# Routed experts: plain indexed copies to one DRAM row per token and choice, summed at the end, in place of indexed adds

**Profiler page.** How to read it: one execution, slowest core, us unless ns; L and a number is a source line. 1 busy time by engine, 2 the same in 40 slices (tenths; PEclk the granted TensorE clock), 3 DMA queues, 4 the chain that set the end, 5 groups by cost and what they waited for, 6 DMA issues and landing times.

```text
span 1870.7 us, 32747 instructions
## 1 busy us (share of the span) xinstructions
PE 1686.0 (90%) x10642; PEld 1191.9 (64%) x10642; DVE 1254.1 (67%) x3893; ACT 1078.5 (58%) x2877; POOL 1030.6 (55%) x1309
## 2 busy tenths in 40 slices
PE   6998899778888899999999999999999965999993
PEld 3666788633333477777777777777777754555552
DVE  5767534488878688888888878877877768222221
ACT  5443433456676667776767677676776742444441
POOL 7997002213222166666666566666666624688883
PEclk9998999879989999999999999999999977999997
DMA  5000000000020010000000000000000045455556
GB/s 171 1 1 2 1 1 1 0 1 1 1 63 18 1 57 18 18 10 18 18 18 10 30 18 14 14 18 29 9 30 9 2 159 180 72 83 83 84 83 173
DMA packets 80998, 71.17 MB, mean 38 GB/s; under 512 B 26433, under 2 KB 77761, under 8 KB 80833
## 3 DMA queue, kind: packets, MB, share of 16 engines
q1 hardware_dynamic: 65472, 48.09, 8.1%
q0 software_dynamic: 15360, 20.98, 7.0%
HBM read 49.92 MB, written 19.14 MB: 37 GB/s over the span
## 4 chain that ended last, share of the span: by engine, by line
PE 53%; DVE 22%; ACT 13%; issue 7%; POOL 3%; DMA 1%; SPq 0%; POOLq 0%; DVEq 0%; ACTq 0%
PE banks L2103 5%; PE banks L2115 4%; PE banks L2083 4%; PE banks L2324 4%; PE banks L2124 3%; DVE wide_x L1277 3%; PE banks L2246 3%; DVE con L1306 3%; PE banks L1900 2%; DVE wugT L1240 2%; PE banks L2156 2%; POOL wdT L863 2%; ACT wide_q L1653 2%; PE banks L2342 2%; PE banks L2173 2%
## 5 line engine op out<-in xcount | busy, mean ns | idle before, releaser
L2083 PE MATMUL banks<-wide_k,wide_q 128*128 128x512 f32 (+3 forms) x1024 | 289.0, 364 | 4.1 <-DVE con L1240 3.4
L783 POOL TENSOR_TENSOR wugT<-wugT,con 128x512 f32<-128x512 f32 (+1 forms) x256 | 233.1, 935 | 6.4 <-DVE con L1212 6.3
L1661 ACT ACTIVATE wugT<-wugT,con 128x512 f32<-128x512 f32 (+1 forms) x256 | 170.3, 666 | 104.3 <-DVE con L1240 103.2
L794 POOL TENSOR_TENSOR attn<-attn 128x320 f32<-128x320 f32 x128 | 112.1, 876 | 184.5 <-DVE attn L1200 184.4
L2083 PEld LDWEIGHTS banks<-wide_k,wide_q 128*128 128x128 f32 x1024 | 165.0, 189 | 47.7 <-issue 26.9
L1240 DVE CUSTOM_DVE_ANT_0 wugT<-banks,wide_mask 128x512 f32<-128x512 f32 (+1 forms) x256 | 157.2, 614 | 52.7 <-PE banks L2083 50.8
L1306 DVE TENSOR_REDUCE con<-banks 128x1 f32<-128x512 f32 x256 | 163.5, 680 | 34.1 <-PE banks L2186 33.8
L2115 PE MATMUL banks<-attn_turned,attn 128*64 128x256 f32 x1280 | 173.2, 392 | 0.0
L1480 DVE TENSOR_TENSOR late<-late,banks 128x256 f32<-128x256 f32 x80 | 33.7, 421 | 194.2 <-ACT late L1809 191.4
L1277 DVE TENSOR_TENSOR wide_x<-attn,wide_x 128x256 fp32r<-128x256 f32 (+1 forms) x256 | 142.5, 595 | 26.6 <-ACT wide_x L1697 26.6
L2324 PE MATMUL banks<-w,late 128*128 x320 | 156.0, 610 | 2.5 <-ACT late L1799 1.8
(11 more groups left out here) (326 smaller groups left out, 4337.5 us busy)
## 6 DMA issues: line engine op xcount, KB each, us to landing
w_stage<-in_L_ffn_wq_dram SPq DMA_DIRECT2D x32, 256.0 KB, 2.5
w<-in_L_ffn_w_dram SPq DMA_DIRECT2D x32, 256.0 KB, 6.1
late<-in_L_ffn_w_dram SPq DMA_DIRECT2D x16, 256.0 KB, 6.2
x<-in_L_attn_x_dram SPq DMA_DIRECT2D x4, 512.0 KB, 8.1
wo_sb<-in_L_ffn_wo_dram SPq DMA_DIRECT2D x1, 2048.0 KB, 8.1
w_stage<-in_L_ffn_wk_dram SPq DMA_DIRECT2D x32, 64.0 KB, 2.4
w_stage<-in_L_ffn_wv_dram SPq DMA_DIRECT2D x32, 64.0 KB, 2.2
y_rows<-x SPq DMA_DIRECT2D x1, 2048.0 KB, 7.7
```

The lines of the kernel that those rows point to most:

```text
L783: nc.gpsimd.tensor_tensor(p, p, rinv[:, m:m + 1].to_broadcast([P, n]), ALU.mult).then_inc(at.sem["norm"], 1)
L1661: nc.scalar.activation(at.prob(m)[:, 0:n], at.prob(m)[:, 0:n], ACT.Exp, bias=negmax[:, m:m + 1], scale=-1.0, accum_out=rowsum[:, m:m + 1]) ...
L2083: ins = nc.tensor.matmul(sbank[:, 0:keys], wide_q[:, side, i, qcols], wide_k[side][:, w, 0:keys], start=(w == 0), stop=(w == 1))
```

**Old kernel.**

- median of three runs: 1870.3 us (1868.88 to 1870.75)
- profiled execution: 1872.59 us, span 1870.7 us
- TensorE busy: 1686.0 us, 90%
- VectorE, ScalarE, GpSimd busy: 67%, 58%, 55%
- mean granted TensorE clock: 0.961 of full speed
- expert loop, first w1/w3 product to last w2 product: 1588.96 to 1840.91 us, 80 tiles
- last scaled result (line 1816) ends: 1842.27 us

**Computes.**

```python
logits = h @ wg                      # (tokens, 16)
gates, chosen = top_k(logits, 4); gates = softmax(gates)
out = x + sum over the 4 choices k of gates[k] * ((silu(h @ w1[e]) * (h @ w3[e])) @ w2[e]),  e = chosen[k]
```

**Patch.** Each pair of token and choice gets a DRAM row of its own, number 4 x token + choice, so GpSimd copies result rows by index instead of adding them; ScalarE therefore scales the one-hots by four numbers a token (four instructions in place of one). The gather rows are worked out from these by a division. `x` and `xn` stay in SBUF and are added there before the loop. At the end all four rows of each token come back into the space of the expert weights; GpSimd adds choices 2 and 3, VectorE adds choices 0 and 1 and that pair to `x`. VectorE signals the gather rows before it makes the second half of the tile owners. There are 79 tiles, and each of the last six scatters waits for the scatter just before it.

```diff
-TILES = B * S * TOPK // P + E
+TILES = B * S * TOPK // P + E - 1
...
-        y_rows = [nc.dram_tensor(f"y_rows{i}", (B * S + P, D), F32).ap() for i in range(2)]
+        y_rows = nc.dram_tensor("y_rows", (B * S * TOPK + P, D), F32).ap()
+        y_back = w13[:].rearrange("p e c i d -> p (e c i d)").rearrange("p (t k d) -> p t k d", t=NT, k=TOPK)
...
-            sync.wait_ge(n1["y"], TB * B)
-            store_sum(0, x)
...
-            sync.wait_ge(a2.sem["yb"], 2 * TB * ROUNDS)
-            store_sum(1, xn)
...
-            sync.wait_ge(m5["y_in"], 64)
             for i in range(2):
-                sync.wait_ge(added[i], 8 * TILES)
+                sync.wait_ge(added[i], 16 * len(range(i, TILES, 2)))
             for b in range(B):
-                for i, to in enumerate((x, xn)):
-                    sync.dma_start(to[:, TB * b:TB * b + TB, :], rows(y_rows[i], b)).then_inc(ld_x[b], 16)
+                sync.dma_start(y_back[:, TB * b:TB * b + TB].rearrange("p t k d -> p t (k d)"),
+                               y_rows[S * TOPK * b:S * TOPK * b + S * TOPK, :].rearrange("(t p k) d -> p t (k d)", p=P, k=TOPK)
+                               ).then_inc(ld_x[b], 16)
...
             for j in range(6):
                 fetch(j)
-            pool.wait_ge(m5["y_in"], 64)
+            pool.wait_ge(m5["idx"], 2)
             for j in range(TILES):
                 if j + 6 < TILES:
                     fetch(j + 6)
                 pool.wait_ge(m5["y"], j + 1)
                 if j >= 2:
                     pool.wait_ge(added[j % 2], 16 * (j // 2))
-                nc.gpsimd.indirect_dma_start(y_rows[j % 2], bass.IndirectOffsetOnAxis(ap=scatter_at[:, j:j + 1], axis=0),
-                                             m_y[:, j % 4, :], None, compute_op=ALU.add).then_inc(added[j % 2], 16)
+                if j + 6 >= TILES:
+                    pool.wait_ge(added[(j - 1) % 2], 16 * ((j - 1) // 2 + 1))
+                nc.gpsimd.indirect_dma_start(y_rows, bass.IndirectOffsetOnAxis(ap=scatter_at[:, j:j + 1], axis=0),
+                                             m_y[:, j % 4, :], None).then_inc(added[j % 2], 16)
+            for b in range(B):
+                rows = slice(TB * b, TB * b + TB)
+                pool.wait_ge(ld_x[b], 32)
+                nc.gpsimd.tensor_tensor(y_back[:, rows, 2], y_back[:, rows, 2], y_back[:, rows, 3], ALU.add).then_inc(m5["pair"], 1)
...
+            owners(slice(0, TILES // 2), span)
             v.wait_ge(m5["hot"], NT)
             owner, owner_gate = bank[7][:, 0:TILES], bank[7][:, TILES:2 * TILES]
-            vch.inc(nc.vector.tensor_scalar(gather_at[:], owner, -1.0, 0.0, ALU.add, ALU.max))
+            step(nc.vector.tensor_scalar(first_of, owner, -1.0, 0.0, ALU.add, ALU.max))
+            step(nc.vector.tensor_scalar(first_of, first_of, 1.0 / TOPK, 0.5 / TOPK - 0.5, ALU.mult, ALU.add))
+            nc.vector.tensor_scalar(gather_at[:], first_of, float(3 << 22), float(3 << 22), ALU.add, ALU.subtract
+                                    ).then_inc(m5["idx"], 1)
             step(nc.vector.tensor_scalar(pad, owner, 0.0, trash[:, 0:1], ALU.is_equal, ALU.mult))
             vch.inc(nc.vector.tensor_copy(g_slot, owner_gate))
             step(nc.vector.scalar_tensor_tensor(scatter_at[:], owner, -1.0, pad, ALU.add, ALU.add))
-            v.sem_inc(m5["idx"], 1)
+            owners(slice(TILES // 2, TILES), weighed.rearrange("p u k w j -> p (u k w j)"))
+            nc.vector.tensor_scalar(expert_of[:], tile_owner, -1.0, None, ALU.add).then_inc(m5["idx"], 1)
+            for b in range(B):
+                rows = slice(TB * b, TB * b + TB)
+                vch.inc(nc.vector.tensor_tensor(x[:, rows, :], x[:, rows, :], xn[:, rows, :], ALU.add))
+            vch.wait(v)
...
             for b in range(B):
-                v.wait_ge(ld_x[b], 48)
+                v.wait_ge(ld_x[b], 32)
                 rows = slice(TB * b, TB * b + TB)
-                nc.vector.tensor_tensor(x[:, rows, :], x[:, rows, :], xn[:, rows, :], ALU.add).then_inc(m5["sum"], 1)
+                for k in range(2):
+                    step(nc.vector.tensor_tensor(x[:, rows, :], x[:, rows, :], y_back[:, rows, k], ALU.add))
+                v.wait_ge(m5["pair"], b + 1)
+                nc.vector.tensor_tensor(x[:, rows, :], x[:, rows, :], y_back[:, rows, 2], ALU.add).then_inc(m5["sum"], 1)
...
-                nc.scalar.activation(weighed[:, t % 4, :, 0, :], tile_hot[:, t % 4], ACT.Copy, scale=token[:, t:t + 1]
-                                     ).then_inc(m5["tok"], 1)
+                for k in range(TOPK):
+                    ins = nc.scalar.activation(weighed[:, t % 4, k, 0, :], tile_hot[:, t % 4, k, :], ACT.Copy, scale=token[:, t, k:k + 1])
+                ins.then_inc(m5["tok"], 1)
...
-            pe.wait_ge(m5["idx"], 1)
             turned(0)
             experts = {}
+            pe.wait_ge(m5["idx"], 2)
```

More of the change, by code:

```diff
@@ L526, in two_layers @@
         m_y = xnT[:].rearrange("p c n -> p (c n)").rearrange("p (u d) -> p u d", d=D)
-        hot = Region(sb("routes", [P, 7 * NT * E + 2 * NT * 8 + 4 * NT * TOPK + 6 * E + NT + 2 * TILES]))
+        hot = Region(sb("routes", [P, 7 * NT * E + 2 * NT * 8 + 4 * NT * TOPK + 6 * E + NT * TOPK + 4 * TILES]))
         gate = hot.take(NT, E)
@@ L540, in two_layers @@
         tiles, base, sum_a, sum_b, limit, trash = (hot.take(E) for _ in range(6))
-        token = hot.take(NT)
+        token = hot.take(NT, TOPK)
         pad = hot.take(TILES)
+        tile_owner = hot.take(TILES)
+        first_of = hot.take(TILES)
         g_slot = hot.take(TILES)
@@ L547, in two_layers @@
         h_rows = nc.dram_tensor("h_rows", (B * S, D), F32).ap()
-        y_rows = [nc.dram_tensor(f"y_rows{i}", (B * S + P, D), F32).ap() for i in range(2)]
+        y_rows = nc.dram_tensor("y_rows", (B * S * TOPK + P, D), F32).ap()
+        y_back = w13[:].rearrange("p e c i d -> p (e c i d)").rearrange("p (t k d) -> p t k d", t=NT, k=TOPK)
         m5 = {n: sem("m5_" + n) for n in ("hT_ps", "hT_sb", "lg_ps", "exp", "shift", "sel", "rank", "row", "tile", "tok", "gat", "hot",
-                                          "idx", "h_in", "y_in", "xT_ps", "xT", "u_ps", "s", "a", "aT_ps", "aT", "y_ps", "y",
+                                          "idx", "h_in", "pair", "xT_ps", "xT", "u_ps", "s", "a", "aT_ps", "aT", "y_ps", "y",
                                           "sum")}
@@ L685, in _ @@
                 load_group(n)
-            def store_sum(i, src):
-                sync.dma_start(y_rows[i][0:B * S, :].rearrange("(t p) d -> p t d", p=P), src[:]).then_inc(m5["y_in"], 16)
-                sync.dma_start(y_rows[i][B * S:B * S + P, :], src[:, 0, :]).then_inc(m5["y_in"], 16)
-            sync.wait_ge(n1["y"], TB * B)
-            store_sum(0, x)
             for n in range(4, ROUNDS):
@@ L1382, in _ @@
             vch.inc(nc.vector.tensor_scalar(limit, ramp[:, 0:E], float(P), None, ALU.mult))
-            vch.inc(nc.vector.tensor_scalar(token, ramp[:, 0:NT], float(P), const("left"), ALU.mult, ALU.subtract))
-            step(nc.vector.tensor_scalar(trash[:, 0:1], const("left"), -1.0, float(B * S + P), ALU.mult, ALU.add))
+            step(nc.vector.tensor_scalar(token[:, :, 0], ramp[:, 0:NT], float(P), const("left"), ALU.mult, ALU.subtract))
+            for k in reversed(range(TOPK)):
+                vch.inc(nc.vector.tensor_scalar(token[:, :, k], token[:, :, 0], float(TOPK), float(k + 1 - TOPK), ALU.mult, ALU.add))
+            step(nc.vector.tensor_scalar(trash[:, 0:1], const("left"), -1.0, float(B * S * TOPK + P), ALU.mult, ALU.add))
             v.wait_ge(m5["hT_ps"], DC * B)
@@ L1459, in _, with owners @@
             span = match.rearrange("p t k e -> p (t k e)")
[L1460 to L1466, removed]
+            def owners(cols_, at):
+                n = cols_.stop - cols_.start
+                cmp = at[:, 0:n * E].rearrange("p (j e) -> p j e", e=E)
+                step(nc.vector.tensor_tensor(cmp, sum_a[:, None, :].to_broadcast([P, n, E]),
+                                             ramp[:, cols_].unsqueeze(2).to_broadcast([P, n, E]), ALU.is_le))
+                step(nc.vector.tensor_reduce(tile_owner[:, cols_], cmp, AX, ALU.add))
+            owners(slice(0, TILES // 2), span)
             v.wait_ge(m5["hot"], NT)
             owner, owner_gate = bank[7][:, 0:TILES], bank[7][:, TILES:2 * TILES]
-            vch.inc(nc.vector.tensor_scalar(gather_at[:], owner, -1.0, 0.0, ALU.add, ALU.max))
+            step(nc.vector.tensor_scalar(first_of, owner, -1.0, 0.0, ALU.add, ALU.max))
+            step(nc.vector.tensor_scalar(first_of, first_of, 1.0 / TOPK, 0.5 / TOPK - 0.5, ALU.mult, ALU.add))
+            nc.vector.tensor_scalar(gather_at[:], first_of, float(3 << 22), float(3 << 22), ALU.add, ALU.subtract
+                                    ).then_inc(m5["idx"], 1)
             step(nc.vector.tensor_scalar(pad, owner, 0.0, trash[:, 0:1], ALU.is_equal, ALU.mult))
```

**Forecast.** It took VectorE to bound the path to the first gather, TensorE the loop, and the exposed tail to decide: -2 - 3.1 + 3 + 9 + 2.5 = +9.4 us, forecast 1879.5 us, 1871 to 1888; slower 0.82, faster 0.11.

**Effect.** Run time stayed within half a per cent, up by 0.39%.

The changed kernel takes 1877.53 us (median of 6 runs, 1874.21 to 1880.0) against 1870.01 us (median of 6); the ratio is 1.0039, 95% interval 1.0029 to 1.0049: slower by about 7 us, inside the range that was forecast. The profiled execution took 1877.54 us.

A forecast was written before the change was run, and what follows sets the result against it.

The forecast's parts named there:

- the loop: Expert loop, TensorE busy all the time: a tile takes about 3.1 us, so one tile fewer brings 3.1 us.
- the last scatters: Tail: last six copies queue every 3.7 us, each landing in 2.9 us; last landing 10.7 us after last result, 3 more.
- the sums behind the return: Kernel end: three VectorE adds of 1.23 us instead of one behind the last piece, 2.5 us more.
- The bytes: Return after the last scatter: 8.4 MB instead of 4.2 at 360 to 390 GB/s, plus 2 us start: 9 us more.
- Cheaper scatters bring nothing inside the loop: Expert loop: TensorE is busy all the time at full clock, so cheaper scatters gain nothing there.
- The earlier row numbers: Before the first gather, on VectorE: one half of the tile owners and the scatter rows move behind the fetches, saving 2 us.

**Why the kernel became slower, and where the prediction was right.**

**The main cause is the return of the results: twice the bytes, and more sums behind them.** From the landing of the last scatter to the end the changed kernel takes 34.3 us, the kernel before 21.1: 13.2 us more. With only two of each token's four rows read back and added, the changed kernel took 1864.03 us and beat the kernel before (ratio 0.9959, 0.9946 to 0.9971), with everything else of the change in place. The prediction named this cause, the direction and nearly the size: its sum was +9.4 us, the ratio gives about 7 and the trace 6.8. That the sum came so near is in part luck, since errors cancelled: the loop (-3.1 forecast, -4.8 measured) and the last scatters (+3, +0.7) came out 4.0 us better than forecast, the sums behind the return (+2.5, +4.6) 2.1 us worse.

**The bytes were sized right.** The prediction took 8.4 MB at 360 to 390 GB/s plus 2 us of start, 9 us more than before; the last quarter came back 23.8 us after the last scatter, against 15.2, so 8.6 us more.

**The sums behind the last quarter were under-sized: 2.5 us forecast, 4.6 us measured.** The prediction priced them at 1.23 us each, VectorE's time alone. Beside a GpSimd sum one takes 3.25 us, so a quarter's three sums take 5.8 us in place of 3.7, while a quarter lands about every 5.3 us: the sums run late, and when the last quarter is there VectorE has another 3.5 us of the third to do. From that landing to the end of the last sum the changed kernel takes 7.2 us, the kernel before 1.25; the store behind it took 3.3 us in place of 4.6, which gives 1.3 us back and was not looked into. With all four sums on VectorE they take 1.24 us each, beside the same transfers, so GpSimd holds VectorE up and the transfers do not. The timeline of the changed kernel shows turns: the GpSimd sum that started at 1848.58 us ends at 1851.95, and the VectorE sum that started at 1849.79 us ends 1.1 us after that. GpSimd waits as well: its sum that came behind a VectorE sum took 3.37 us (at 1848.58), one that came first 2.43 (at 1864.42). The Trainium skill, "SBUF — State Buffer", section "Who interferes with whom", says that a VectorE instruction with two SBUF inputs contends with a GpSimd instruction that reads SBUF, that the ports they share are an exclusive lock, and that the order of issue decides which of the two blocks; the trace agrees, with these 3.25 us against 1.23 and 3.37 against 2.43.

**Transfer and sums run side by side at nearly the same length, so neither alone gives the loss back.** Half the bytes with the sums unchanged took 1875.27 us; all the bytes with GpSimd's sums moved to VectorE took 1876.3 us; half the bytes with two sums a quarter, both on VectorE, took 1864.03 us, against 1877.53 for the changed kernel. In the traces the 34.3 us of return become 31.3, 31.6 and 19.1 us. The first two gains are small beside the spread of the runs (ratios to the kernel before 1.0024 and 1.003 against 1.0039, with intervals that overlap), so that they are gains at all rests on the traces too.

**"Cheaper scatters bring nothing inside the loop" was wrong.** The prediction read TensorE's 100% busy between 1600 and 1700 us as the limit of the whole loop. GpSimd was slower: a gather of 0.99 us, an adding scatter of 1.58 us and 0.30 us of issue at each are 3.17 us a tile, more than the 3.06 us that TensorE needs. GpSimd showed only 80% busy because those gaps are not busy time. The chain of waits of the kernel before (start us, us, what) shows where this came out:

```profile
1691.21 0.88 PE banks L2342 x4
...
1692.90 0.60 POOL y_rows L877
...
1701.12 0.99 POOL wdT L863
...
1812.26 3.66 DMA wdT<-h_rows,gather_at
...
1815.96 0.44 PE banks L2308 x2
```

Up to 1692 us the chain runs on TensorE, while the lead of six gathered tiles lasts; from there to 1812 us, about half the loop, it runs on GpSimd's gathers and scatters, and it comes back to TensorE by a late gather. At 0.11 us for each of the 38 tiles or so of that stretch, that is about 4 us. With adds replaced by copies and nothing else, the kernel before took 1861.35 us (ratio 0.995), and from first gather to last result 254.1 us in place of 257.9. In the changed kernel that stretch shrinks by 4.8 us: 3.06 for the tile left out and about 4 for the scatters, less 2.3 that the start of the loop lost (last section).

**The earlier row numbers gave 2.4 us for a forecast of 2.** The first products then lost about 2.3 us at a lower clock, so on balance this part brought nothing; that the earlier start is what kept the clock low is not shown.

**The wait of the last six scatters was over-sized: +3 us forecast, +0.7 us measured.** The prediction let a copy land like the gather, in 2.9 us; it lands in 2.38 us, so the six start 3.1 to 3.6 us apart (1821.77, 1824.92, 1828.37, 1831.92, 1835.07 and 1838.21 us), not much more than a tile. The first starts 0.4 us after its result and the fourth 1.6; only the last two, whose results come faster, fall far behind (3.4 and 5.7). The wait still costs about 4.3 us against waiting only for the scatter before that one: with padding rows of its own for every tile the changed kernel took 1873.55 us (ratio to the kernel before 1.0016, 1.0007 to 1.0025).

**What to carry to other kernels.**

Replacing adds in DRAM by copies moves the adding to the end, where nothing hides it: price the return, bytes and sums together, on the exposed tail before counting what the loop gains, and price a sum with the other engine at work beside it. GpSimd and VectorE took turns at sums that both read from SBUF, so the split sum was longer than VectorE's alone (5.8 us a quarter against 5.0). An engine at 80% busy whose gaps are all "issue" can set the pace though another shows 100%: add the issue gaps to its period, and follow the chain of waits through the whole loop, before calling another engine the limit.

**What the runs showed of the hardware that was not expected.**

An indexed copy of 128 rows occupied GpSimd for 0.97 to 0.99 us, and landed 2.38 us after its issue; with an add, the same scatter took 1.58 us of GpSimd and landed after 3.65 us.

The second w1/w3 product ran at half clock in the changed kernel and at full clock before. Two stretches of each kernel, one around the first and one around the second product (window us, length, busy of TensorE, its weight loads, VectorE, ScalarE and GpSimd, then the granted clock as a share of full speed, DMA share, GB/s); first the kernel before, then the changed one:

```profile
1587.40:1592.50 5.10, 4.19 (x8) 1.80 (x8) 0.00 (x0) 1.91 (x3) 3.88 (x5) 0.53 0.34 106
1592.50:1597.00 4.50, 2.94 (x12) 1.47 (x11) 1.18 (x3) 1.80 (x6) 0.55 (x1) 1.00 0.19 58
```

```profile
1582.40:1587.70 5.30, 4.39 (x7) 1.83 (x8) 3.78 (x4) 1.91 (x3) 4.38 (x4) 0.50 0.26 74
1587.70:1593.00 5.30, 4.50 (x10) 1.93 (x9) 0.42 (x1) 1.22 (x4) 1.62 (x2) 0.50 0.25 74
```

At 0.50 (1.2 GHz) the product took 3.78 us, at 1.00 (2.4 GHz) 1.98 us. Ahead of the first of the two products, from the last one-hot product to the first transpose, TensorE had stood idle for 4.3 us in the changed kernel and for 6.5 us before. All five traces of the changed kernel and its variants show 3.78 us, both traces with the order of before 1.98 us. What made the clock rise sooner there was not tried and stays open.
